# Products of the first shared quarter placed inside the attention stage, with new engine orders up to the experts

**Profile.** The page is one execution under the profiler, slowest core; times in us unless marked ns, Lnnn a source line. Parts: engine busy times, 40 slices in busy tenths (PEclk is TensorE's granted clock), DMA queues, the critical chain, the costliest instruction groups (busy, mean ns, idle before and its releaser), DMA issues.

```text
span 259.1 us, 4309 instructions
## 1 busy us (share of the span) xinstructions
PE 222.3 (86%) x1600; PEld 214.7 (83%) x1600; DVE 179.3 (69%) x376; ACT 152.6 (59%) x309; POOL 94.3 (36%) x94
## 2 busy tenths in 40 slices
PE   0378457589799999999999999999999999999960
PEld 0357346489699999999999999999999999999950
DVE  3776480656898785997859679497796885967301
ACT  2668809165576864845859466585594765858000
POOL 3327017110007231140006818458186350724640
PEclk9999956658999999999999999999999999999996
DMA  6795110107901207047083564744837548171363
GB/s 226 262 205 147 44 40 0 40 0 241 285 3 54 92 25 231 3 135 281 3 317 42 143 249 53 276 119 86 324 40 203 186 52 318 25 194 9 44 131 122
DMA packets 26125, 34.02 MB, mean 131 GB/s; under 512 B 4493, under 2 KB 22857, under 8 KB 26057
## 3 DMA queue, kind: packets, MB, share of 16 engines
q1 hardware_dynamic: 21016, 26.67, 31.7%
q0 software_dynamic: 3968, 5.25, 12.0%
q10 hardware_dynamic: 1120, 1.84, 2.1%
HBM read 28.76 MB, written 6.55 MB: 136 GB/s over the span
## 4 chain that ended last, share of the span: by engine, by line
PE 69%; DVE 13%; ACT 6%; DMA 6%; issue 2%; POOL 2%; POOLq 1%; SPq 0%; DVEq 0%
PE ps L693 19%; PE ps L695 19%; PE ps L694 19%; PE ps L722 3%; DMA acc_rows<-y_sb,tok_idx 2%; ACT xg L502 2%; PE ps L903 2%; POOL acc_rows L673 2%; DMA x_sb<-acc_rows 2%; PE ps L920 2%; DVE stats L1000 2%; DVE x_sb L1080 2%; DMA ctx_sb<-in_ctx_dram 1%; ACT xy L472 1%; PE ps L859 1%
## 5 line engine op out<-in xcount | busy, mean ns | idle before, releaser
L440 ACT ACTIVATE gl<-ps,bias_t 128x320 f32<-128x320 f32 (+1 forms) x96 | 48.1, 507 | 41.4 <-PE ps L695 41.2
L673 POOL DMA_INDIRECT acc_rows<-y_sb,tok_idx x24 | 45.3, 1888 | 70.1 <-DVE y_sb L1190 63.3
L660 POOL DMA_INDIRECT xg<-x_rows,tok_idx x24 | 30.4, 1268 | 45.5 <-DVE tok_idx L1294 19.9
L1148 DVE TENSOR_TENSOR h_lo<-gl,h_hi 128x640 fp32r<-128x640 f32 (+1 forms) x48 | 37.0, 780 | 6.6 <-ACT h_hi L422 5.5
L693 PE MATMUL ps<-xgt_hi,w_hi 128*128 128x320 f32 x128 | 40.1, 313 | 0.0
L695 PE MATMUL ps<-xgt_hi,w_lo 128*128 128x320 f32 x128 | 39.6, 310 | 0.0
L694 PE MATMUL ps<-xgt_lo,w_hi 128*128 128x320 f32 x128 | 39.6, 309 | 0.0
L1146 DVE CAST h_hi<-gl 128x640 fp32r<-128x640 f32 x32 | 15.7, 492 | 24.0 <-ACT gl L440 23.8
L694 PEld LDWEIGHTS ps<-xgt_lo,w_hi 128*128 128x128 f32 x128 | 24.1, 188 | 0.0
L693 PEld LDWEIGHTS ps<-xgt_hi,w_hi 128*128 128x128 f32 x128 | 24.1, 188 | 0.0
L695 PEld LDWEIGHTS ps<-xgt_hi,w_lo 128*128 128x128 f32 x128 | 24.0, 188 | 0.0
(11 more groups left out here) (202 smaller groups left out, 610.5 us busy)
## 6 DMA issues: line engine op xcount, KB each, us to landing
w_raw<-in_L_ffn_w_dram SPq DMA_DIRECT2D x16, 1024.0 KB, 6.8
w_raw<-in_L_ffn_sw_dram SPq DMA_DIRECT2D x4, 1024.0 KB, 8.1
x_sb<-in_x_dram SPq DMA_DIRECT2D x4, 256.0 KB, 5.1
ctx_sb<-in_ctx_dram ACTq DMA_DIRECT2D x4, 256.0 KB, 5.5
x_rows<-x SPq DMA_DIRECT2D x4, 256.0 KB, 2.1
acc_rows<-x_sb SPq DMA_DIRECT2D x4, 256.0 KB, 3.8
wu_raw<-in_L_ffn_wu_dram SPq DMA_DIRECT2D x3, 256.0 KB
out_dram<-acc_rows ACTq DMA_DIRECT2D x1, 768.0 KB, 4.6
```

Of the source, the lines that this page charges most:

```text
L440: act.activation(gl[par][:, f, 0:n], src[:, 0:n], ACT.Gelu, bias=bias).then_inc(gelu_done, 1)
L660: pool.indirect_dma_start(out=xg[0:n, (e % 2) * CH + c, :], out_offset=None, in_=x2_rows[:, :], in_offset=bass.IndirectOffsetOnAxis(ap=tok ...
L673: pool.indirect_dma_start(out=acc_rows[:, :], out_offset=bass.IndirectOffsetOnAxis(ap=tok_idx[0:n, col:col + 1], axis=0), in_=y_sb[0:n, e ...
L1148: dve.tensor_tensor(lo, src, hi.bitcast(f32), ALU.subtract).then_inc(h_split, 1)
```

**Old kernel.**

| | before |
|---|---|
| median of 3 runs (lowest to highest) | 261.85 us (261.68 to 262.26) |
| the profiled execution: its time, its span | 260.86 us, 259.1 us |
| TensorE matmul busy | 222.3 us (86%) |
| VectorE busy | 179.3 us (69%) |
| ScalarE busy | 152.6 us (59%) |
| GpSimd busy | 94.3 us (36%) |
| mean granted TensorE clock | 0.946 |

**Computes.**

```
x = x + tanh(g_xattn) * cross(layernorm(x), ctx)      # x: 4 batches x 256 x 256
    cross: x in blocks of 1x128, ctx in blocks of 128x128, both scaled by their
    largest value, rounded to fp8 (e4m3) and scaled back; then x_q @ ctx_q^T
x = x + tanh(g_ffn) * ffn(layernorm(x))               # 1024 tokens, width 256
    ffn: logits = t @ gate_w; softmax; top 2 of 8 experts, at most 160 slots
         for each of the two choices
         expert: gelu(t w1 + b1) w2 + b2 + gelu(t wd) wu   (256 -> 1024 -> 256)
         out  = sum of the two kept experts, weighted, + 0.2 * shared expert(t)
```

**Change tried.** The products of shared quarter 0 (`up(0)`) are issued in pieces among the attention of batches 2 and 3, and `down(0)` and `down(1)` in pieces among `up(1)` and `up(2)`; each piece is a range of hidden tiles. The buffers of the attention stage are laid out so that the hidden buffers of unit 0 no longer share their space, and one buffer for the powers of two serves all batches and both operands instead of one for each. The second transposed batch moves from a hidden bank to the bank that the routing uses. ScalarE splits the shared weights in pieces among the attention steps, it touches the gelu function once early, and the exponential of the softmax becomes a power with base e on GpSimd, ahead of the gathers. Batch 0's attention result is scaled and added by VectorE straight from the accumulator banks, as batch 3's was before. The orders of ScalarE, VectorE and TensorE up to the experts are rewritten. From unit 2 on the loop is the old one.

The diff, cut to its core:

```diff
@@ -124,16 +125,17 @@
         x2t_hi = sb("x2t_hi", [P, KD, T], f32r)
         x2t_lo = sb("x2t_lo", [P, KD, T], f32r)
 
-        early = ExitStack()
-        xy, xp, cy, cp = (early.enter_context(nc.sbuf_tensor(name, [P, NT, D], f32)) for name in ("xy", "xp", "cy", "cp"))
-        xm, cm = (early.enter_context(nc.sbuf_tensor(name, [P, NT, D], bf16)) for name in ("xm", "cm"))
-
-
-        xq_t = early.enter_context(nc.sbuf_tensor("xq_t", [P, B, KD, S], bf16))
-        early.close()
-        h_hi = sb("h_hi", [P, 2, FT, EC], f32r)
-        h_lo = sb("h_lo", [P, 2, FT, EC], f32r)
-        gl = [sb(f"gl{par}", [P, FU, EC]) for par in range(2)]
+        h_hi, h_lo, gl = [sb("h_hi0", [P, FT, EC], f32r)], [sb("h_lo0", [P, FT, EC], f32r)], [sb("gl0", [P, FU, EC])]
+
+
+        with ExitStack() as early:
+            xy, cy = (early.enter_context(nc.sbuf_tensor(name, [P, NT, D], f32)) for name in ("xy", "cy"))
+            power = early.enter_context(nc.sbuf_tensor("power", [P, TB, D], f32))
+            xm, cm = (early.enter_context(nc.sbuf_tensor(name, [P, NT, D], bf16)) for name in ("xm", "cm"))
+            xq_t = early.enter_context(nc.sbuf_tensor("xq_t", [P, B, KD, S], bf16))
+        h_hi.append(sb("h_hi1", [P, FT, EC], f32r))
+        h_lo.append(sb("h_lo1", [P, FT, EC], f32r))
+        gl.append(sb("gl1", [P, FU, EC]))
 
         lg = sb("lg", [P, NT, E])
...
@@ -198,15 +202,15 @@
         H_PS = ps[0:3]
         ACC = ps[3:5]
         ROWS_A, ROWS_B = ps[5], ps[6]
-        X2T = (H_PS[0], H_PS[2], ROWS_A, ROWS_B)
         MISC = ps[7]
+        X2T = (H_PS[0], MISC, ROWS_A, ROWS_B)
         FIRST_DISPATCH = (ROWS_A, ROWS_B)
         LOGITS = MISC[:, 0:NT * 2 * E]
         COUNT = MISC[:, 128:128 + NT * TOPK * E]
         TABLE = MISC[:, 256:256 + 3 * NG]
         WEIGHTS = MISC[:, 336:336 + 3 * NG]
-        COLUMNS = MISC[0:(B - 1) * TB * KD, 288:288 + P]
-        EVERYWHERE = MISC[:, 416:416 + NT * KD]
+        COLUMNS = [bank[0:(B - 1) * TB * KD, 288:288 + P] for bank in (MISC, H_PS[2])]
+        EVERYWHERE = [bank[:, 416:416 + NT * KD] for bank in (MISC, H_PS[2])]
 
 
         BLOCKS = ((slice(0, 1), TB * KD), (slice(1, B), (B - 1) * TB * KD))
...
@@ -510,49 +526,72 @@
 
 
             centre(0)
-            scale_ctx(0)
+            scale_x(0)
             centre(1)
             act.wait_ge(gates_in, 32)
             act.activation(tanh_g[:, :], gates[:, :], ACT.Tanh).then_inc(tanh_done, 1)
-            scale_x(0)
+            act.activation(warm[:, :], gates[:, :], ACT.Gelu)
+            scale_ctx(0)
+            centre(2)
+            x_out(0)
+            w1_high(0, 0)
+            scale_ctx(1)
+            scale_ctx(2)
             ctx_out(0)
-            scale_ctx(1)
-            centre(2)
             scale_x(1)
-            x_out(0)
-            attention_out(0)
-            scale_ctx(2)
+            w1_high(0, 1)
+            scale_x(2)
+            ctx_out(1)
+            act.wait_ge(small_in, SMALL)
+            wd_high(0)
+            scale_ctx(3)
             centre(3)
-            ctx_out(1)
+            ctx_out(2)
+            w2_high(0, 0)
             x_out(1)
-            scale_x(2)
-            attention_out(1)
-            scale_ctx(3)
+            scale_x(3)
             x2t_high(0)
-            ctx_out(2)
-            x_out(2)
-            split_w1(0)
-            scale_x(3)
-            attention_out(2)
-            x2t_high(1)
-            ctx_out(3)
+            w2_high(0, 1)
             act.wait_ge(bias_ps, 1)
             act.activation(bias_t[:, :], H_PS[1][:, 0:NBIAS], ACT.Copy).then_inc(bias_done, 1)
-            split_w2(0, 0)
+            attention_out(1)
+            x_out(2)
+            act.wait_ge(bias_done, 1)
+            gelu(0, 0)
+            gelu(0, 1)
+            attention_out(2)
+            hidden_hi(0, 0, 0)
+            gelu(0, 2)
+            ctx_out(3)
             x_out(3)
-            split_w2(0, 1)
-            gelus(0, 0, {2: lambda: (x2t_high(2), x2t_high(3))})
-            gelus(1, 1)
-
-            for u in range(UNITS - 2):
+            x2t_high(1)
+            gelus(0, range(3, FU))
+            gelu(1, 0)
+            wu_high(0)
+            gelu(1, 1)
+            x2t_high(2)
+            hidden_hi(1, 1, 0)
+            gelu(1, 2)
+            x2t_high(3)
+            gelus(1, range(3, FU))
+            gelus(2, range(0, FT))
+            w1_high(3, 0)
+            gelus(2, range(FT, FU))
+            w1_high(3, 1)
+            wd_high(3)
+            dispatch_hi(0, 0)
+            dispatch_hi(0, 1)
+            gelus(3)
+
+            for u in range(2, UNITS - 2):
                 e = u + 2 - NQ0
-                if 0 <= e < E:
+                if e < E:
                     dispatch_hi(e, 0)
                 if new_set(u + 2):
                     split_w1(u + 2)
                 if new_set(u + 1):
                     split_w2(u + 1, 0)
-                if 0 <= e < E:
+                if e < E:
                     dispatch_hi(e, 1)
                 if not by_rows(u):
                     expert_out(u, 0)
...
                     expert_out(u, 1)
-                if u == 0:
-
-                    act.wait_ge(ex_in_done, 2)
-                    act.activation(ex[:, :, :], ex_in[:, :, :], ACT.Exp).then_inc(ex_done, 1)
-                gelus(u + 2, u % 2)
+                gelus(u + 2)
 
             for c in range(2):
                 split_w2(UNITS - 1, c)
...
@@ -639,17 +681,18 @@
             for b in range(2, B):
                 centre_by(b)
                 inverse_std(b, mean_var, rstd, ln1_stats, ln1_rstd)
-                if b == 2:
-                    gated_scales(1)
+            gated_scales(1)
+            w1_low(0)
+            w1_low(1)
+            inverse_std(0, mean_var2, rstd2, ln2_stats, ln2_rstd)
             table_consts()
-            for b in range(B):
+            for b in range(1, B):
                 inverse_std(b, mean_var2, rstd2, ln2_stats, ln2_rstd)
-                for k in range(KD if b == 1 else 0):
-
-                    pool.wait_ge(w1_hi_done, k + 1)
-                    pool.tensor_tensor(w1_lo[:, k, :], w1_raw[:, k, :], w1_hi[:, k, :].bitcast(f32),
-                                       ALU.subtract).then_inc(w1_lo_done, 1)
-
+
+            pool.wait_ge(ex_in_done, 2)
+            pool.wait_ge(consts, N_CONST)
+            pool.tensor_tensor(ex[:, :, :].rearrange("p i e -> p (i e)"), euler[:, :, :].rearrange("p i e -> p (i e)"),
+                               ex_in[:, :, :].rearrange("p i e -> p (i e)"), ALU.pow).then_inc(ex_done, 1)
 
             def gather(e):
 
...
@@ -745,10 +788,8 @@
             def transpose_x2(b):
                 pe.wait_ge(x2_done, b + 1)
 
-                if b == 0:
-                    pe.wait_ge(idents, 3)
-                elif b >= 2:
-                    pe.wait_ge(*((cq_t_done, B), (xq_t_done, B))[b - 2])
+                if b:
+                    pe.wait_ge(*((c_rec_done, 1), (cq_t_done, B), (xq_t_done, B))[b - 1])
                 for t in range(TB):
                     for k in range(KD):
                         last = pe.transpose(X2T[b][:, k * S + t * P:k * S + (t + 1) * P],
...
@@ -756,7 +797,7 @@
                 last.then_inc(x2t_ps, 1)
 
             def logits(b):
-                pe.wait_ge(x2t_done, b + 1)
+                pe.wait_ge(x2t_done, max(b + 1, 2))
                 if b == 0:
                     pe.wait_ge(split_gate, 1)
                 for i in range(TB * b, TB * (b + 1)):
@@ -769,37 +810,20 @@
 
             pe.wait_ge(idents, 3)
 
-            column_maxima(0)
-            to_every_row(0)
-            transpose_ctx(0)
-            column_maxima(1)
-            to_every_row(1)
-            transpose_x(0)
-            attention(0)
-            transpose_ctx(1)
-            transpose_x(1)
-            attention(1)
-            transpose_x2(0)
-            transpose_ctx(2)
-            pe.wait_ge(small_in, SMALL)
-            pe.transpose(H_PS[1][:, 0:NBIAS], bias_raw[:, :], ident_f[0:NBIAS, 0:NBIAS]).then_inc(bias_ps, 1)
-            transpose_x(2)
-            attention(2)
-            transpose_x2(1)
-            transpose_ctx(3)
-            transpose_x(3)
...
@@ -920,12 +949,6 @@
                             last = pe.transpose(bank[0:n, spot:spot + P], yt[:, d, c * P:c * P + n], ident_f[:, :])
                     last.then_inc(y_ps, 1)
 
-            def rest_of_attention_stage():
-                transpose_x2(2)
-                transpose_x2(3)
-                for b in range(1, B):
-                    logits(b)
-
             def slot_counts():
 
                 pe.wait_ge(one_hot_done, TOPK)
@@ -953,19 +976,74 @@
                     last = pe.matmul(WEIGHTS, lo_hot[:, c, :], hi_wt[:, c, :], start=c == 0, stop=c == NT * TOPK - 1)
                 last.then_inc(weights_ps, 1)
 
-            up(0, {0: lambda: logits(0), 4: rest_of_attention_stage, 7: slot_counts})
-            up(1, {6: slot_table})
-            for u in range(UNITS - 2):
```

(322 more changed lines are left out.)

202 lines of the change are left out of this document (103 added, 99 removed).

**Predicted.** TensorE was taken to bound the kernel from about 76 us on, waiting before that for attention's ScalarE and VectorE steps. Of 14.4 us recoverable about 10.5 return: 261.85 - 10.5 = 251.3 us, between 246.0 and 257.5.

**After the run.** The edit saved 6.2% of the run time.

The changed kernel takes 245.47 us (245.2 to 245.96, four runs) where the kernel before took 261.76 us beside it: a ratio of 0.9378, with a 95% interval of 0.9356 to 0.9401. The profiled execution took 245.63 us with a span of 243.9 us. The one of the kernel before took 260.86 us with 259.1 us, so the traces show 15.2 us of the 16.3 us between the medians.

What follows compares the result with a forecast made beforehand.

Steps and rivals of the forecast that it cites:

- TensorE idles and runs at the lower clock in the attention stage: In 30 to 35 and 45 to 60 us, 9.3 us idle plus 5.1 us from lower clock: 14.4 us recoverable.
- Batch 3's logits come about 10 us earlier: End of attention: shared-quarter products put into TensorE's gaps bring the last batch's gate logits forward by about 10 us.
- The chain and the products behind it move with them; of 14.4 us about 10.5 come back: From logits to experts: routing, not shortened, and later products shift earlier; some idle remains, so about 10.5 us are saved.
- The expert stage keeps its pace: From the experts on: the stage should take as long as before, with no gain or loss.
- The softmax power on GpSimd could hold the gathers and make the kernel slower: Ahead of the gathers: up to 25 us for 72 columns, logits no earlier, kernel about 270 us; chance of slower 0.10.

**Why the prediction was wrong.**

The kernel became faster, as forecast, but by 16.3 us where 10.5 us was forecast (251.3 us, range from 246.0 us); the measured 245.47 us lies below the range.

**Main cause of the measured outcome.** Ahead of the experts TensorE has nearly the same work in both kernels, and its idle time and its lower clock there are what was saved. Up to the first product of expert 0 it was idle for 27.9 us before (97.28 - 69.42) and 17.6 us after (80.62 - 63.03), and busy for 69.4 us before and for 63.0 us after; 0.7 us of the busy time are the products of the slot weights, which moved behind that point. By TensorE's account nearly all of the saving lies in 30 to 60 us; ahead of that it was busy for 16.0 us in the kernel before and 15.7 us after. Length, busy us (and instructions) of TensorE, its weight loads, VectorE, ScalarE and GpSimd, then granted clock, DMA share and GB/s, before and after:

```profile
30.00:60.00 30.00, 18.61 (x92) 16.84 (x93) 16.37 (x48) 14.76 (x33) 7.84 (x8) 0.61 0.06 21
```

```profile
30.00:60.00 30.00, 28.85 (x253) 27.21 (x251) 26.28 (x72) 21.17 (x55) 5.14 (x16) 0.99 0.32 107
```

Idle time fell there from 11.4 to 1.2 us, and the clock, which stood at one of two levels in these stretches, 0.50 or 1.00 of full speed, was nearly always at the higher one. The first expert product moved from 97.3 to 80.6 us, and all but 1.5 us of these 16.7 us reached the end. Three parts of the change show in the runs. With the products of the first quarter taken out of the attention of batches 2 and 3 the kernel took 249.34 us, 3.9 us more. With 42 products of quarters 0 and 1 that stand ahead of batch 3's logits put behind them it took 252.77 us, 7.3 us more. And the kernel before with only two rounding constants of VectorE moved ahead of steps that wait for ScalarE took 256.24 us, 5.2 us less than it took in the same session (1.9 to 6.9 us by the interval). How the 16.3 us divide is not shown: the three were not run together, the 7.3 us hold some 3 us from a fallen clock and the expert stage besides the products, and the other new orders of ScalarE and VectorE and the shared buffer were not run alone.

**TensorE idles and runs at the lower clock in the attention stage.** Right. Four windows of five microseconds were counted (30 to 35 and 45 to 60 us), with 14.4 us to win; in the same windows the kernel after has 0.5 us of idle time and a clock of at least 0.96. The count left out the two windows between them, where the kernel before was idle for 2.1 us and worked at 0.50 and 0.66:

```profile
35.00:40.00 5.00, 4.27 (x22) 3.59 (x23) 2.84 (x10) 1.75 (x3) 0.58 (x2) 0.50 0.15 52
40.00:45.00 5.00, 3.62 (x20) 3.18 (x18) 0.27 (x1) 5.00 (x16) 4.53 (x2) 0.66 0.00 0
```

**Batch 3's logits come about 10 us earlier.** Right in the number: VectorE's first copy of the gate logits (the gate copy), which needs batch 3's, came 9.7 us earlier, at 56.03 us instead of 65.71 us. But the prediction spoke only of products put into gaps, and these are the smaller part of it: without the products among the attention the copy came 2.7 us later, and batch 3's attention 1.0 us sooner (42.4 instead of 43.4 us), while the two rounding constants alone brought the copy of the kernel before forward by 5.0 us. The new orders, which the prediction does not name, did more here, so the number came out right for a reason that it does not give.

**The chain and the products behind it move with them; of 14.4 us about 10.5 come back.** This is the step that failed. It took the stretch from the logits to the experts as fixed, like a latency. The routing chain did keep its length, 10.0 us from the gate copy to the product that makes the token table before and 10.7 us after (56.03 to 66.77 us). What lies behind it was no latency but TensorE's backlog, the products still to be done: by the trace 29.3 of the 31.6 us before were TensorE at work, at full clock, with no wait in front of the first expert product, while the slack behind the routing was 8 us by the prediction's own account. The new order did 61 of these products ahead of the logits (223 lay behind them before, 162 after, by the records), so from the table's product to the experts it took 13.9 us instead of 21.6, and the whole stretch shrank to 24.6 us, 7.0 us that the sum did not have; 0.7 us of them are the moved slot weights. The run that put 42 products behind the logits again made the stretch 31.1 us, while the gate copy stayed within 0.3 us; some 2 us of this growth are the fallen clock. The discount from 14.4 to 10.5 us rested on no row either: up to the experts 10.3 us of idle time and 6.4 us of busy time were saved, more than the 14.4 us that the four windows held.

**The expert stage keeps its pace.** Nearly: 163.3 us from the first expert product to the end of the span, against 161.8 us.

**The softmax power on GpSimd could hold the gathers and make the kernel slower.** The mechanism showed, without its price, and its premise, that the logits come no earlier, did not hold. The power of 72 columns took 12.26 us, half of the bound of 25 us that was drawn up from a power of two columns, and the first gather waited for it, though the token table was written at 68.8 us. Timeline of GpSimd after:

```profile
59.76 12.26 POOL L694 TENSOR_TENSOR ex<-euler,ex_in 128x72 f32<-128x72 f32 x1 [9.71 <-DVE ex_in L1312]
72.22 1.23 POOL L703 DMA_INDIRECT xg<-x_rows,tok_idx  x1 [0.19 <-issue]
```

But with the exponential back on ScalarE the gathers began at 70.0 us and the kernel took 246.42 us (245.11 to 247.79), no less. What ended last in front of the experts was VectorE's low part of the gathered rows, behind its weight split; TensorE waited there for 1.2 us. So in the kernel after the stretch is no longer TensorE's alone: in its 24.6 us VectorE was busy for 22.4 us, as long as TensorE.

**What to carry to other kernels.**

Ahead of a stage that one engine bounds, count that engine's work on both sides of each dependency, not only when the dependency ends: a long stretch behind a mark may be backlog, and work moved from behind the mark into idle time ahead of it then shortens the stretch (by 6.3 us here, without the moved slot weights), on top of what brings the mark itself forward (9.7 us). Test whether a stretch is latency or backlog by the engine's busy share in it (29.3 of 31.6 us here) and by the wait in front of the next stage's first product: there was none before, and 1.2 us after, when another engine's queue ended last. In program order, look for a step that is ready but stands behind one that waits for another engine; two such lines were worth 5.2 us here (1.9 to 6.9), and the next such wait (7.3 us) took back part of what the first two gave.

**What the runs showed of the hardware.**

GpSimd's subtractions of two 128x1024 operands held up small steps of VectorE that ran beside them. Timelines of VectorE and then GpSimd in the kernel after:

```profile
16.70 2.17 DVE L1133 TENSOR_TENSOR x_gain<-x_rec,rstd 128x4 f32<-128x4 f32 x1
...
20.19 0.16 DVE L1133 TENSOR_TENSOR x_gain<-x_rec,rstd 128x4 f32<-128x4 f32 x1
...
20.73 0.43 DVE L1121 TENSOR_SCALAR cm<-power 128x512 bf16<-128x512 f32 x1
...
21.73 2.46 DVE L1121 TENSOR_SCALAR cm<-power 128x512 bf16<-128x512 f32 x1
```

```profile
16.49 2.36 POOL L674 TENSOR_TENSOR w_lo<-w_raw,w_hi 128x1024 fp32r<-128x1024 f32 x1 [0.53 <-ACT w_hi L399]
21.41 2.48 POOL L674 TENSOR_TENSOR w_lo<-w_raw,w_hi 128x1024 fp32r<-128x1024 f32 x1 [2.57 <-ACT w_hi L399]
```

A step of 0.16 us took 2.17 us and ended at 18.87 us, with GpSimd's at 18.85 us; one of 0.43 us took 2.46 us and ended 0.3 us behind GpSimd's. With the subtractions on VectorE the two steps took 0.17 and 0.43 us, and the kernel 243.65 us, 1.8 us less. The Trainium skill, SBUF — State Buffer, "Who interferes with whom", says that a VectorE instruction with two inputs in SBUF contends with a GpSimd instruction that reads SBUF, and that the one that comes second is blocked until the first is done; by that rule the first step, with two such inputs, had to wait, and the trace agrees. The second step has one input; that GpSimd's work held it up is what the run shows.

The stretch behind a wait of TensorE can cost more than the wait. In the run with 42 products behind the logits a wait of 2.5 us ended at 51.3 us, and the granted clock was 0.50 in 50 to 60 us: TensorE made 25 products in 55 to 60 us, busy all the time, where the kernel after made 47 with 4.96 us busy. An estimate from the two traces: the sixteen products of the logits took 3.5 us instead of 1.7, and the 21 large ones behind them 4.6 us instead of 2.5, so 3.9 us were lost. In the kernel before, waits of 5.5 and 5.0 us were each followed by products at 0.50 (35 to 40 and 50 to 60 us). Not every wait was: behind waits of 1.3 and 1.7 us, with the products taken out of the attention, the clock stayed at 1.00 in 35 to 45 us.
